# A recommender tower on eight cores: layer 2 with samples on partitions, layer 3 as a weighted sum on VectorE, and the last pieces of the second half cut in two

## The chip, the cores and the metric

One Trainium2 chip, all eight of its cores. The batch of 2048 samples is cut into eight shares of 256, one per core, and no core talks to another. The metric is the device time of the slowest core, in microseconds (us).

## The reference, cut to what matters

```python
# ids (2048, 26), 26 tables of 128 columns, dense features x (2048, 128)
e     = stack([tbl_f[ids[:, f]] for f in range(26)], axis=1)      # (2048, 26, 128)
sd    = einsum('bfd,bd->bf', e, x)                                # 26 products with x
pairs = einsum('bfd,bgd->bfg', e, e)[:, upper triangle]           # 325 pairs
h = concatenate([x, sd, pairs, x], axis=1)                        # (2048, 607)
h = maximum(h @ W_top1 + b_top1, 0)                               # 512
h = maximum(h @ W_top2 + b_top2, 0)                               # 256
y = h @ W_top3                                                    # (2048, 1)
```

## The kernel before, in words

Each core has 256 samples, held as two halves of 128 (`s` = 0 and 1). Ten small tables are looked up by one-hot matmuls (L551, L574). The other sixteen fields are gathered row by row: GpSimd issues 32 indirect DMAs (L333), four for each set of 32 samples (`rows`), with eight sets, four per half. TensorE transposes a set (`turn`, L585, four transposes into `ps_turn`), and ScalarE copies it into `ET` (L451), where each sample is a column of 27 features. `grams` (L601) then multiplies, four samples at a time, eight matmuls per set, `ET` by itself into `ps_gram`. VectorE copies two of the four diagonal blocks out (L381) and ScalarE the other two (L458), into `gram`, which is laid over the tables' buffer and is called `small_raw` in the rows.

When all grams of a half are out, DMAs bring strips of `gram` onto the partitions of `z`, the input of layer 1: SyncE (SP) issues them (L310), and for the second half ScalarE issues the chunks 1 and 2 (L474). Layer 1 starts with the dense part (L608, which needs x and weights alone) and adds four chunks of `z` (L616, 16 matmuls of 128x128). Both halves have their own bank of `ps_acc`. VectorE adds the bias and takes the ReLU of the four blocks (L384) into `h1`.

Before the change layer 2 has the outputs on partitions: two output blocks of 128, each four matmuls (L626) with the weights as the stationary operand, evicted with bias and ReLU into `h2` (L384 on VectorE; block 0 of the second half L462 on ScalarE). Layer 3 is two matmuls with one column of weights each (L638), giving one row of 128 results on partition 0, which ScalarE copies to `y`, 1x256 (L466). One DMA writes `y` (L313).

The order on each engine is written out by hand and every engine runs its own list in order. At the end of the program TensorE has: grams of set 6, turn of set 7, dense part of half 1, grams of set 7, layers 2 and 3 of half 0, then layers 1, 2 and 3 of half 1. All weights lie in one tensor `w_all`, loaded by one DMA on SP (L300) as soon as the rows of the first half's last set are in; the sum of the two dense parts (L403) is its first use. fp32 matmuls show as two records in the trace, so 16 matmuls are x32.

Of the kernel before, what the change touches and what calls it, by code (L numbers as in the profile page):

```python
# [7 lines left out]
P = 128  # L8
# [74 lines left out]
L2_BLOCKS = H2 // P  # L83
# [58 lines left out]
B1_AT = W3_AT + L2_BLOCKS  # L142
B2_AT = B1_AT + L1_BLOCKS
W_COLS = B2_AT + L2_BLOCKS


def lay_out_weights(w1, b1, w2, b2, w3):
# [7 lines left out]
def build(nc, x_t, ids, small, table, weights, out):  # L155
    with ExitStack() as ctx:
# [35 lines left out]
        b1_sb = w_all[:, B1_AT:B2_AT]  # L192
        b2_sb = w_all[:, B2_AT:W_COLS]
        h1 = sb("h1", [P, L1_BLOCKS, B])
        h2 = sb("h2", [P, L2_BLOCKS, B])
        y = sb("y", [1, B])
# [18 lines left out]
        starts_added = sem("starts_added")  # L215
        w_in = sem("w_in")
# [21 lines left out]
        turn_out = sem("turn_out")  # L238
        x_out = sem("x_out")
# [3 lines left out]
        z_in = [[sem(f"z_in{s}_{c}") for c in range(PAIR_CHUNKS)] for s in range(SUBS)]  # L243
        Z_LOADS = [len(strips) for strips in CHUNK_STRIPS]
        layer_1_done = sem("layer_1_done")
        layer_2_done = sem("layer_2_done")
        layer_3_done = sem("layer_3_done")
        h1_out = sem("h1_out")
        h2_out_act = sem("h2_out_act")
        h2_out_dve = sem("h2_out_dve")  # L250
# [3 lines left out]
        def gram_block(s, g, r):  # L254

            slot = (GRAMS * s + g) % GRAM_SLOTS * PER
            at = s * P + r * QUADS + g * PER
            return (gram[0:COLS, :, at:at + PER],
                    ps_gram[r * FPAD:r * FPAD + COLS, slot:slot + PER, r * COLS:(r + 1) * COLS].rearrange("i q j -> i j q"))


        def layer_1_bank(s, m):
            return ps_acc[:, s, m * P:(m + 1) * P]

        def layer_2_bank(s, m):
            return ps_turn[:, m, 0, :] if s == 0 else ps_gram[:, m * GROUP, :]

        def layer_3_bank(s):
            return ps_gram[0:1, PER + s, :]
# [13 lines left out]
        @block.sync  # L283
        def _(sp):
            sp.dma_start(ids_sb[:, :], ids).then_inc(ids_in, 16)
            for t in range(OH):
                if t >= TABLES_AHEAD:

                    sp.wait_ge(small_in[t - TABLES_AHEAD] if t > TABLES_AHEAD else first_in[1], 16)
                if t == 0:  # L290

                    for h in range(2):
                        half = slice(h * HALF * D, (h + 1) * HALF * D)
                        sp.dma_start(small_raw[:, t, half], small[t, :, half]).then_inc(first_in[h], 16)
                    continue
                sp.dma_start(small_raw[:, t, :], small[t, :, :]).then_inc(small_in[t], 16)
                if t == 1:
                    sp.dma_start(x_sb[:, :], x_t).then_inc(x_in, 16)
            sp.wait_ge(rows_in[0][GRAMS - 1], 16 * SET_GATHERS)
            sp.dma_start(w_all[:, :], weights).then_inc(w_in, 16)  # L300
            for s in range(SUBS):

                sp.wait_ge(gram_out_act, 2 * GRAMS * (s + 1))
                sp.wait_ge(gram_out_dve, 2 * GRAMS * (s + 1))
# [12 lines left out]
        def _(pool):  # L317
# [6 lines left out]
                               pattern=[[-1, P]], channel_multiplier=1).then_inc(consts, 1)  # L324

# [16 lines left out]
        def _(dve):  # L342
# [43 lines left out]
            def layer_1_out(s):  # L386
                dve.wait_ge(layer_1_done, s + 1)
                for m in range(L1_BLOCKS):
                    biased_relu(h1[:, m, s * P:(s + 1) * P], layer_1_bank(s, m), b1_sb[:, m:m + 1]).then_inc(h1_out, 1)

            def layer_2_out(s, m):
                dve.wait_ge(layer_2_done, L2_BLOCKS * s + m + 1)
                biased_relu(h2[:, m, s * P:(s + 1) * P], layer_2_bank(s, m), b2_sb[:, m:m + 1]).then_inc(h2_out_dve, 1)
# [12 lines left out]
            layer_1_out(0)  # L406
            gram_out(1, 2)
            gram_out(1, 3)
            layer_2_out(0, 0)
            layer_2_out(0, 1)  # L410
            layer_1_out(1)
            layer_2_out(1, 1)

        @block.scalar
        def _(act):
# [44 lines left out]
            def layer_2_out_last():  # L460
                act.wait_ge(layer_2_done, L2_BLOCKS + 1)
                act.activation(h2[:, 0, P:2 * P], layer_2_bank(1, 0), ACT.Relu, bias=b2_sb[:, 0:1]).then_inc(h2_out_act, 1)  # L462

            def layer_3_out():
                act.wait_ge(layer_3_done, SUBS)
                act.activation(y[:, :].rearrange("o (s b) -> o s b", s=SUBS), ps_gram[0:1, PER:PER + SUBS, :],  # L466
                               ACT.Copy).then_inc(y_done, 1)

            def strips_out():
                act.wait_ge(gram_out_act, 2 * GRAMS * SUBS)  # L470
                act.wait_ge(gram_out_dve, 2 * GRAMS * SUBS)
# [56 lines left out]
            turned_out(1, 3)  # L528
            gram_out(1, 3)
            strips_out()  # L530
            act.wait_ge(w_in, 16)
            layer_2_out_last()
            layer_3_out()

        @block.tensor
        def _(pe):
# [42 lines left out]
            def turn(s, g):  # L579
                n = GRAMS * s + g  # L580
                if n >= TURN_SLOTS:
                    pe.wait_ge(turn_out, n + 1 - TURN_SLOTS)
                pe.wait_ge(rows_in[s][g], 16 * SET_GATHERS)
                for k in range(SET_GATHERS):
                    last = pe.transpose(ps_turn[:, n % TURN_SLOTS, k, :], rows[:, n, k, :], ident[:, :])  # L585
                last.then_inc(turned, 1)

            def grams(s, g):
# [5 lines left out]
                pe.wait_ge(turn_out, n + 1)  # L594
                if n >= GRAM_SLOTS:
# [7 lines left out]
                last.then_inc(gram_done, 1)  # L603

            def layer_1_dense(s, blocks=range(L1_BLOCKS)):

                for m in blocks:
                    pe.matmul(layer_1_bank(s, m), w1_dense[:, m * P:(m + 1) * P], x_sb[:, s * P:(s + 1) * P],  # L608
                              start=(m == 0), stop=False)

            def layer_1(s):
                for c in range(PAIR_CHUNKS):
                    pe.wait_ge(z_in[s][c], 16 * Z_LOADS[c])
                    k = CHUNK_ROWS[c]
                    for m in range(L1_BLOCKS):
                        last = pe.matmul(layer_1_bank(s, m), w1_pairs[0:k, c, m * P:(m + 1) * P],  # L616
                                         z[0:k, c, s * P:(s + 1) * P],
                                         start=False, stop=(c == PAIR_CHUNKS - 1 and m == L1_BLOCKS - 1))
                last.then_inc(layer_1_done, 1)

            def layer_2(s):
                for m in range(L2_BLOCKS):
                    for c in range(L1_BLOCKS):
                        if m == 0:
                            pe.wait_ge(h1_out, L1_BLOCKS * s + c + 1)
                        last = pe.matmul(layer_2_bank(s, m), w2_sb[:, c, m * P:(m + 1) * P], h1[:, c, s * P:(s + 1) * P],  # L626
                                         start=(c == 0), stop=(c == L1_BLOCKS - 1))
                    last.then_inc(layer_2_done, 1)

            def layer_3(s):  # L630
                for c in range(L2_BLOCKS):
                    if s == 0:
                        pe.wait_ge(h2_out_dve, c + 1)
                    elif c == 0:
                        pe.wait_ge(h2_out_act, 1)
                    else:
                        pe.wait_ge(h2_out_dve, L2_BLOCKS + 1)
                    last = pe.matmul(layer_3_bank(s), w3_sb[:, c:c + 1], h2[:, c, s * P:(s + 1) * P],  # L638
                                     start=(c == 0), stop=(c == L2_BLOCKS - 1))
                last.then_inc(layer_3_done, 1)  # L640
# [37 lines left out]
            pe.wait_ge(turn_out, SETS)  # L678
            layer_2(0)
            pe.wait_ge(gram_out_act, 2 * GRAMS * SUBS)  # L680
            pe.wait_ge(gram_out_dve, 2 * GRAMS * SUBS)
            layer_3(0)
            layer_1(1)
            layer_2(1)
            layer_3(1)
# [38 lines left out]
```

## Time and profile before

| | us |
|---|---|
| median of 3 runs | 79.15 |
| lowest and highest of them | 78.0, 83.21 |
| the profiled execution's own time | 79.03 |
| its span on the slowest core (core 2), first to last instruction | 77.2 |
| spans of the eight cores | 73.9 to 77.2 |
| busy: TensorE, VectorE, ScalarE, GpSimd | 62.6, 37.0, 39.0, 44.6 |

The profiled execution has 1.8 us outside the span of its slowest core. Busy shares are means over a program with stages that have different limits: lookups until about 37 us, then grams and layer 1 of the first half beside the last gathers, and from about 60 us a chain in which engines take turns.

### The profile page before, as it was taken

How to read it: one execution, taken by the hardware profiler on the slowest of the kernel's cores; microseconds unless marked ns; L12 is line 12 of the kernel's file. 1: busy time of each engine (PE TensorE's matmuls, PEld its weight loads, DVE VectorE, ACT ScalarE, POOL GpSimd, SP SyncE). 2: the span in 40 equal slices, each digit the busy share in tenths (PEclk: the TensorE clock that was granted, in tenths of full speed). 3: DMA queues.
4: the chain of work that ended last, by engine and by line, in shares of the span. 5: the costliest groups of instructions: out<-in, count | busy, mean ns of one | idle time of the engine just before them, and what ended most of it. 6: DMA issues, size and time to landing. Idle time of an engine off the chain costs nothing.

```text
span 77.2 us, 1245 instructions; the slowest of 8 cores (73.9 to 77.2 us)
## 1 busy us (share of the span) xinstructions
PE 62.6 (81%) x471; PEld 57.4 (74%) x471; DVE 37.0 (48%) x82; ACT 39.0 (51%) x63; POOL 44.6 (58%) x64
## 2 busy tenths in 40 slices
PE   5929997668999988597791399997999979679790
PEld 4718896548979877596790399996999969279650
DVE  1299948997299799980033003360304405200510
ACT  6888549990799979955133053344530533000011
POOL 4477888888887888888878887888500000000000
PEclk9999999995599999999999965999999999999999
DMA  0979799788797784298996111225310000330000
GB/s 9 171 180 348 254 216 267 250 244 216 183 250 157 195 297 127 59 238 272 285 300 174 45 34 34 66 57 99 77 34 0 0 0 0 46 74 0 0 8 1
DMA packets 4085, 10.17 MB, mean 132 GB/s; under 512 B 997, under 2 KB 2030, under 8 KB 3950
## 3 DMA queue, kind: packets, MB, share of 16 engines
q1 hardware_dynamic: 2790, 7.87, 34.8%
q0 software_dynamic: 1024, 2.10, 13.4%
q10 hardware_dynamic: 264, 0.11, 1.0%
q8 instruction: 4, 0.07, 0.3%
q14 instruction: 3, 0.02, 0.1%
HBM read 9.62 MB, written 0.00 MB: 125 GB/s over the span
## 4 chain that ended last, share of the span: by engine, by line
POOL 36%; PE 30%; DMA 16%; issue 8%; ACT 5%; DVE 2%; SPq 0%
POOL rows L333 30%; PE ps_gram L601 16%; DMA rows<-table,ids_at 10%; PE ps_acc L616 10%; POOL pause L338 5%; DMA z<-small_raw 3%; PE ps_gram L626 3%; ACT ET L451 3%; DMA ids_sb<-ids 2%; ACT small_raw L458 2%; PE ps_turn L585 1%; DVE small_raw L381 1%; DVE h L384 1%; PE ps_gram L638 1%; ACT y L466 0%
## 5 line engine op out<-in xcount | busy, mean ns | idle before, releaser
L333 POOL DMA_INDIRECT rows<-table,ids_at x32 | 35.5, 1108 | 9.0 <-POOL pause L338 6.0
L574 PE MATMUL ps_acc<-one_hot_vector,parts 128*128 128x256 f32 x128 | 19.0, 305 | 2.2 <-DVE parts L375 0.7
L574 PEld LDWEIGHTS ps_acc<-one_hot_vector,parts 128*128 128x128 f32 x128 | 17.3, 208 | 3.2 <-ACT ET L445 1.6
L601 PE MATMUL ps_gram<-ET 128*122 128x104 f32 x128 | 16.3, 289 | 1.9 <-ACT ET L451 1.0
L601 PEld LDWEIGHTS ps_gram<-ET 128*122 128x122 f32 x128 | 15.7, 205 | 2.5 <-ACT ET L451 1.4
L381 DVE COPY small_raw<-ps_gram 26x208 f32<-26x208 f32 x16 | 5.8, 363 | 19.9 <-PE ps_gram L601 19.7
L370 DVE TENSOR_SCALAR one_hot_vector<-ids_off 128x512 fp32r<-128x512 f16 x32 | 14.2, 513 | 0.0
L458 ACT ACTIVATE small_raw<-ps_gram 26x208 f32<-26x208 f32 x16 | 5.4, 338 | 15.7 <-PE ps_gram L601 15.5
L375 DVE TENSOR_TENSOR parts<-small_raw,parts 128x1024 fp32r<-128x1024 f32 x9 | 10.8, 1217 | 4.2 <-ACT parts L421 4.2
L421 ACT ACTIVATE parts<-small_raw 128x1024 fp32r<-128x1024 f32 x9 | 9.6, 1061 | 5.1 <-DMA small_raw<-small 5.1
L451 ACT ACTIVATE ET<-ps_turn 128x512 f32<-128x512 f32 x8 | 8.8, 1096 | 3.0 <-PE ps_turn L585 2.9
L585 PE MATMUL ps_turn<-ident,rows 128*128 128x128 f32 x32 | 4.9, 275 | 4.4 <-DMA rows<-table,ids_at 4.4
L616 PE MATMUL ps_acc<-z,w_all 128*128 128x128 f32 (+2 forms) x64 | 7.6, 276 | 1.0 <-DMA z<-small_raw 1.0
L616 PEld LDWEIGHTS ps_acc<-z,w_all 128*128 128x128 f32 (+2 forms) x64 | 7.3, 192 | 1.2 <-DMA z<-small_raw 1.2
L338 POOL MEMSET pause<- 128x256 f32 x22 | 8.0, 364 | 0.0
L585 PEld LDWEIGHTS ps_turn<-ident,rows 128*128 128x128 f32 x32 | 3.6, 142 | 4.9 <-issue 3.6
L445 ACT ACTIVATE ET<-ps_acc 128x256 f32<-128x256 f32 x10 | 6.3, 626 | 1.7 <-PE ps_acc L574 1.7
L384 DVE TENSOR_SCALAR h<-ps_acc,w_all 128x128 f32<-128x128 f32 x8 | 2.3, 345 | 8.5 <-PE ps_acc L616 8.5
L551 PE MATMUL ps_acc<-one_hot_first,small_raw 128*128 128x256 f32 x16 | 3.7, 386 | 1.4 <-DVE one_hot_first L359 1.4
L462 ACT ACTIVATE h<-ps_gram,w_all 128x128 f32<-128x128 f32 x1 | 0.4, 367 | 8.5 <-PE ps_gram L626 8.5
L551 PEld LDWEIGHTS ps_acc<-one_hot_first,small_raw 128*128 128x128 f32 x16 | 3.0, 190 | 2.0 <-DMA small_raw<-small 1.6
L427 ACT ACTIVATE one_hot_scalar<-ids_off,minus_chunk 128x256 fp32r<-128x256 f16 x8 | 3.4, 494 | 0.0
(42 smaller groups left out, 41.3 us busy)
## 6 DMA issues: line engine op xcount, KB each, us to landing
small_raw<-small SPq DMA_DIRECT2D x9, 512.0 KB, 5.7
w_all<-weights SPq DMA_DIRECT2D x1, 2052.0 KB, 10.8
small_raw<-small SPq DMA_DIRECT2D x2, 256.0 KB, 4.6
rows<-table,ids_at POOLq DMA_INDIRECT x32, 4.6
z<-small_raw SPq DMA_DIRECT2D x3, 64.0 KB, 2.6
x_sb<-x_t SPq DMA_DIRECT2D x1, 128.0 KB, 5.7
z<-small_raw SPq DMA_DIRECT2D x2, 50.0 KB
z<-small_raw ACTq DMA_DIRECT2D x1, 64.0 KB, 3.4
```

What stands on the lines that cost most here:

```text
L333: pool.indirect_dma_start(out=rows[:, GRAMS * s + g, k, :], out_offset=None, in_=table, in_offset=bass.IndirectOffsetOnAxis(ap=ids_at[:, n ...
L338: pool.memset(pause[:, :], 0.0).then_inc(paused, 1)
L370: dve.tensor_scalar(one_hot_vector[:, k % PAIR_SLOTS, :, c, :], ids_off[:, t:t + 2, :], float(c), None, ALU.is_equal).then_inc(one_hot_vec ...
L375: dve.tensor_tensor(parts[:, (t - 1) % PART_SLOTS, 1, :], small_raw[:, t, :], parts[:, (t - 1) % PART_SLOTS, 0, :], ALU.subtract).then_inc ...
L421: act.activation(parts[:, (t - 1) % PART_SLOTS, 0, :], small_raw[:, t, :], ACT.Copy).then_inc(part_hi, 1)
L451: act.activation(ET[:, s, g * PER:(g + 1) * PER, :, 1 + OH:FEATURES].rearrange("d q r f -> d f r q"), ps_turn[:, n % TURN_SLOTS, :, :].rea ...
L458: act.activation(*gram_block(s, g, r), ACT.Copy).then_inc(gram_out_act, 1)
L551: last = pe.matmul(ps_acc[:, 0, 0:B], small_raw[:, 0, c * D:(c + 1) * D], one_hot_first[:, c, :], start=(c == 0), stop=(c == CHUNKS - 1))
L574: last = pe.matmul(ps_acc[:, t % 2, 0:B], parts[:, (t - 1) % PART_SLOTS, part, c * D:(c + 1) * D], one_hot, start=(c + part == 0), stop=(p ...
L585: last = pe.transpose(ps_turn[:, n % TURN_SLOTS, k, :], rows[:, n, k, :], ident[:, :])
L601: last = pe.matmul(ps_gram[0:GRAM_ROWS, n % GRAM_SLOTS * PER + q, 0:QUAD * COLS], rows_used, quad[:, :, 1:FEATURES], start=True, stop=True)
L616: last = pe.matmul(layer_1_bank(s, m), w1_pairs[0:k, c, m * P:(m + 1) * P], z[0:k, c, s * P:(s + 1) * P], start=False, stop=(c == PAIR_CHU ...
```

## The change

1. The last set's transposes go two into each of the two slots of `ps_turn`; ScalarE copies the first two out and VectorE the other two, 128x256 each. The turn waits until the slot of set 6 is out.
2. The last set's grams signal after four matmuls and after eight; both engines copy blocks of 26x104 instead of 26x208, twice as many.
3. Layer 1 of the second half lies in two banks: its blocks 0 and 1 in bank 1, blocks 2 and 3 in bank 0, which the first half used. Blocks 0 and 1 signal two matmuls before the others. VectorE evicts 0 and 1, ScalarE 2 and 3. The dense part of half 1 waits until the first half's blocks are out.
4. Layer 2 has samples on partitions: `h1` is the stationary operand and 256 columns of weights move, four matmuls of 128x256, after one matmul of one partition that puts the bias in place (a row of ones times `b2`). `b2` is a tensor of its own, 1 KB, loaded by SP after the fourth table; the row of ones is a memset on GpSimd, ahead of its wait for the ids.
5. Layer 3 is one VectorE instruction per half: ReLU of the bank, times the weights, with the sum over the 256 columns as its accumulator output. The layer 3 weights are repeated on all partitions, so `w_all` has 4356 columns instead of 4104. `h2`, its evictions, the layer 3 matmuls and the copy of `y` are gone.
6. `y` is one column of 128 partitions per half. SP writes each half with a DMA of its own, 128 pieces of 4 bytes, instead of one row of 1 KB.

```diff
-               w3.reshape(L2_BLOCKS, P).T, b1.reshape(L1_BLOCKS, P).T, b2.reshape(L2_BLOCKS, P).T]
+               np.broadcast_to(w3.reshape(1, H2), (P, H2)), b1.reshape(L1_BLOCKS, P).T]
...
-            sp.wait_ge(y_done, 1)
-            sp.dma_start(out.rearrange("b o -> o b"), y[:, :]).then_inc(y_out, 16)
-            sp.wait_ge(y_out, 16)
+            for s in range(SUBS):
+                sp.wait_ge(y_done, s + 1)
+                sp.dma_start(out[s * P:(s + 1) * P, :], y[:, s:s + 1]).then_inc(y_out, 16)
+            sp.wait_ge(y_out, 16 * SUBS)
...
+            def layer_3(s):
+
+                dve.wait_ge(layer_2_done, s + 1)
+                dve.scalar_tensor_tensor(weighted[:, s, :], layer_2_bank(s), 0.0, w3_sb[:, :], ALU.max, ALU.mult,
+                                         accum_out=y[:, s:s + 1]).then_inc(y_done, 1)
...
+            def last_turned_out():
+                act.wait_ge(turned, SETS)
+                act.activation(*last_turn_half(0), ACT.Copy).then_inc(turn_out, 1)
+
+            def layer_1_out_last():
+                act.wait_ge(layer_1_done, SUBS + 1)
+                for m in range(L1_BLOCKS // 2, L1_BLOCKS):
+                    act.activation(h1[:, m, P:2 * P], layer_1_bank(1, m), ACT.Relu, bias=b1_sb[:, m:m + 1]).then_inc(h1_out_act, 1)
...
-                last.then_inc(gram_done, 1)
...
+                    if q == PER - 1 or (n == LAST and q == PER // 2 - 1):
+                        last.then_inc(gram_done, 1)
...
+            def layer_2_bias(s):
+
+                pe.matmul(layer_2_bank(s), one_row[:, :], b2_sb[:, :], start=True, stop=False)
...
+                    last = pe.matmul(layer_2_bank(s), h1[:, c, s * P:(s + 1) * P], w2_sb[:, c, :],
+                                     start=False, stop=(c == L1_BLOCKS - 1))
+                last.then_inc(layer_2_done, 1)
```

TensorE's list from the last set's turn to the end of the program, before the change (L585 turn, L608 dense part, L601 grams, L626 layer 2, L638 layer 3, L616 layer 1):

```order
L585 MATMUL ps_turn<-ident,rows 128x128 x4
L608 MATMUL ps_acc<-x_sb,w_all 128x128 x4
L601 MATMUL ps_gram<-ET 122x104 x8
L626 MATMUL ps_turn<-h,w_all 128x128 x8
L638 MATMUL ps_gram<-h,w_all 1x128 x2
L616 MATMUL ps_acc<-z,w_all 128x128 x16
L626 MATMUL ps_gram<-h,w_all 128x128 x8
L638 MATMUL ps_gram<-h,w_all 1x128 x2
```

The same stretch of TensorE's list after it (L673 the bias row, L683 layer 2, L665 layer 1):

```order
L629 MATMUL ps_turn<-ident,rows 128x128 x4
L657 MATMUL ps_acc<-x_sb,w_all 128x128 x4
L647 MATMUL ps_gram<-ET 122x104 x8
L673 MATMUL ps_turn<-b_sb,one_row 128x256
L683 MATMUL ps_turn<-w_all,h 128x256 x4
L673 MATMUL ps_turn<-b_sb,one_row 128x256
L665 MATMUL ps_acc<-z,w_all 128x128 x16
L683 MATMUL ps_turn<-w_all,h 128x256 x4
```

Both layer 2 stages have half as many matmuls of twice the width, the two bias rows lie ahead of layer 1, and nothing of layer 3 is left on TensorE.

VectorE's list from the first half's layer 1 blocks to the end, before (L381 gram blocks, L384 bias and ReLU):

```order
L384 TENSOR_SCALAR h<-ps_acc,w_all 128x128 x4
L381 COPY small_raw<-ps_gram 26x26x8 x4
L384 TENSOR_SCALAR h<-ps_turn,w_all 128x128 x2
L384 TENSOR_SCALAR h<-ps_acc,w_all 128x128 x4
L384 TENSOR_SCALAR h<-ps_gram,w_all 128x128
```

and after (L417 half of the last turn, L413 the halved gram blocks, L427 layer 3):

```order
L407 TENSOR_SCALAR h<-ps_acc,w_all 128x128 x4
L404 COPY small_raw<-ps_gram 26x26x8 x2
L417 COPY ET<-ps_turn 128x8x4x8
L413 COPY small_raw<-ps_gram 26x26x4 x4
L427 SCALAR_TENSOR_TENSOR weighted,y<-ps_turn,w_all 128x256
L407 TENSOR_SCALAR h<-ps_acc,w_all 128x128 x2
L427 SCALAR_TENSOR_TENSOR weighted,y<-ps_turn,w_all 128x256
```

VectorE has taken over half of the last turn and all of layer 3, and has two layer 1 blocks less.

## Rows read from the trace of the kernel before

**Rows 1.** Spans and mean granted TensorE clock, the two slowest cores
```profile
core 2: 77.2 us, clock 0.956
...
core 5: 76.0 us, clock 0.978
```

**Rows 2.** Chain that ended last, core 2: start us, us, what
```profile
35.92 7.67 DMA rows<-table,ids_at
...
60.65 0.34 ACT small_raw L458
...
61.37 1.05 ACT ET L451
...
62.46 1.97 PE ps_gram L601 x16
...
64.45 0.36 DVE small_raw L381
...
65.28 2.67 DMA z<-small_raw
...
71.87 0.36 DVE h L384
...
72.28 2.17 PE ps_gram L626 x16
...
74.47 0.36 DVE h L384
...
74.88 0.39 PE ps_gram L638 x2
...
75.30 0.37 ACT y L466
```

**Rows 3.** Timeline, core 2: start, us, instruction, idle before it, releaser
```profile
58.96 1.13 DVE L384 TENSOR_SCALAR h<-ps_acc,w_all 128x128 f32<-128x128 f32 x4 [3.25 <-PE ps_acc L616]
...
60.88 1.06 PE L608 MATMUL ps_acc<-x_sb,w_all 128*128 128x128 f32 x8
...
68.00 3.84 PE L616 MATMUL ps_acc<-z,w_all 128*128 128x128 f32 x32 [0.95 <-DMA z<-small_raw]
71.87 1.13 DVE L384 TENSOR_SCALAR h<-ps_acc,w_all 128x128 f32<-128x128 f32 x4 [5.26 <-PE ps_acc L616]
...
75.69 0.29 SPq L313 DMA_DIRECT2D out<-y  x1
```

**Rows 4.** Waits of SP's queue, core 2: us in total, times, longest
```profile
SPq L156 <- DMA out<-y: 0.8, 1, 0.8
```

**Rows 5.** Groups by shape, core 2: count, busy us, mean ns, idle before
```profile
L445 ACT ACTIVATE ET<-ps_acc 128x256 f32<-128x256 f32 x10 | 6.3, 626 | 1.7 <-PE ps_acc L574 1.7
...
L551 PE MATMUL ps_acc<-one_hot_first,small_raw 128*128 128x256 f32 x16 | 3.7, 386 | 1.4 <-DVE one_hot_first L359 1.4
...
L355 DVE TENSOR_SCALAR ids_off<-ps_turn,minus_first 128x256 f16<-128x256 f32 x1 | 0.5, 484 | 0.7 <-PE ps_turn L542 0.7
```

**Rows 6.** DMA issues, core 2: count, KB each, median us from issue to landing
```profile
w_all<-weights SPq DMA_DIRECT2D x1, 2052.0 KB, 10.8
...
z<-small_raw ACTq DMA_DIRECT2D x1, 64.0 KB, 3.4
ids_sb<-ids SPq DMA_DIRECT2D x1, 42.0 KB, 1.9
```

**Rows 7.** Timeline of core 2 around the rows of the second half's first set
```profile
31.67 0.33 SPq L300 DMA_DIRECT2D w_all<-weights  x1
...
43.73 0.63 PE L585 MATMUL ps_turn<-ident,rows 128*128 128x128 f32 x4 [2.96 <-DMA rows<-table,ids_at]
44.20 6.92 PE L601 MATMUL ps_gram<-ET 128*122 128x104 f32 x48
```

**Rows 8.** Timeline of core 5, the same place
```profile
43.32 0.63 PE L585 MATMUL ps_turn<-ident,rows 128*128 128x128 f32 x4 [2.63 <-DMA rows<-table,ids_at]
43.78 5.26 PE L601 MATMUL ps_gram<-ET 128*122 128x104 f32 x48
```

More of the change, by code:

```diff
@@ L82 @@
 L1_BLOCKS = H1 // P
-L2_BLOCKS = H2 // P
 F32 = mybir.dt.float32
@@ L141, with lay_out_weights, build @@
 W3_AT = W2_AT + L1_BLOCKS * H2
[L142 to L147, printed above, removed]
+B1_AT = W3_AT + H2
+W_COLS = B1_AT + L1_BLOCKS
+def lay_out_weights(w1, b1, w2, w3):
     by_part = [lay_out_w1(w1).transpose(1, 0, 2).reshape(P, (PAIR_CHUNKS + 2) * H1),
                w2.reshape(L1_BLOCKS, P, H2).transpose(1, 0, 2).reshape(P, L1_BLOCKS * H2),
-               w3.reshape(L2_BLOCKS, P).T, b1.reshape(L1_BLOCKS, P).T, b2.reshape(L2_BLOCKS, P).T]
+               np.broadcast_to(w3.reshape(1, H2), (P, H2)), b1.reshape(L1_BLOCKS, P).T]
     return np.concatenate(by_part, axis=1)
-def build(nc, x_t, ids, small, table, weights, out):
+def build(nc, x_t, ids, small, table, weights, b2, out):
     with ExitStack() as ctx:
@@ L246, in build, with gram_block, layer_1_opens, layer_1_closes @@
         layer_2_done = sem("layer_2_done")
-        layer_3_done = sem("layer_3_done")
         h1_out = sem("h1_out")
-        h2_out_act = sem("h2_out_act")
-        h2_out_dve = sem("h2_out_dve")
+        h1_out_act = sem("h1_out_act")
         y_done = sem("y_done")
         y_out = sem("y_out")
[L254 to L259, printed above, removed]
-        def layer_1_bank(s, m):
[L263 to L269, printed above, removed]
+        def gram_block(s, g, r, first=0, count=PER):
+            slot = (GRAMS * s + g) % GRAM_SLOTS * PER + first
+            at = s * P + r * QUADS + g * PER + first
+            return (gram[0:COLS, :, at:at + count],
+                    ps_gram[r * FPAD:r * FPAD + COLS, slot:slot + count, r * COLS:(r + 1) * COLS].rearrange("i q j -> i j q"))
+        def layer_1_bank(s, m):
+            bank = 0 if s == 0 or m >= L1_BLOCKS // 2 else 1
+            return ps_acc[:, bank, m * P:(m + 1) * P]
+        def layer_1_opens(s, m):
+            return m == 0 or (s == 1 and m == L1_BLOCKS // 2)
+        def layer_1_closes(s, m):
+            return m == L1_BLOCKS - 1 or (s == 1 and m == L1_BLOCKS // 2 - 1)
+        def layer_2_bank(s):
+            return ps_turn[:, s, 0:H2 // P, :].rearrange("p k n -> p (k n)")
+        LAST = SETS - 1
+        def last_turn_bank(k):
+            return ps_turn[:, LAST % TURN_SLOTS if k < SET_GATHERS // 2 else (LAST + 1) % TURN_SLOTS, k, :]
+        def last_turn_half(h):
+            k = h * SET_GATHERS // 2
+            f = 1 + OH + k * SET_FIELDS
+            slot = LAST % TURN_SLOTS if h == 0 else (LAST + 1) % TURN_SLOTS
+            return (ET[:, SUBS - 1, (GRAMS - 1) * PER:, :, f:f + SET_FIELDS * SET_GATHERS // 2].rearrange("d q r f -> d f r q"),
+                    ps_turn[:, slot, k:k + SET_GATHERS // 2, :].rearrange("d k (f r q) -> d (k f) r q", f=SET_FIELDS, q=PER))
         def spread_of(t):
@@ L405, in _ @@
             gram_out(1, 1)
-            layer_1_out(0)
+            layer_1_out(0, range(L1_BLOCKS))
             gram_out(1, 2)
[L408 to L412, printed above, removed]
+            last_turned_out()
+            gram_out_last()
+            layer_3(0)
+            layer_1_out(1, range(L1_BLOCKS // 2))
+            layer_3(1)
         @block.scalar
@@ L458, in gram_out, with gram_out_last, last_turned_out @@
                     act.activation(*gram_block(s, g, r), ACT.Copy).then_inc(gram_out_act, 1)
[L460 to L467, printed above, removed]
+            def gram_out_last():
+                for half in range(2):
+                    act.wait_ge(gram_done, SETS + half)
+                    for r in (2, 3):
+                        act.activation(*gram_block(SUBS - 1, GRAMS - 1, r, half * PER // 2, PER // 2),
+                                       ACT.Copy).then_inc(gram_out_act, 1)
+            def last_turned_out():
+                act.wait_ge(turned, SETS)
[4 more added lines that the diff above has]
+                    act.activation(h1[:, m, P:2 * P], layer_1_bank(1, m), ACT.Relu, bias=b1_sb[:, m:m + 1]).then_inc(h1_out_act, 1)
             def strips_out():
-                act.wait_ge(gram_out_act, 2 * GRAMS * SUBS)
-                act.wait_ge(gram_out_dve, 2 * GRAMS * SUBS)
+                act.wait_ge(gram_out_act, GRAMS_OUT[1])
+                act.wait_ge(gram_out_dve, GRAMS_OUT[1])
                 for c in BY_ACT:
@@ L583, in turn @@
                 pe.wait_ge(rows_in[s][g], 16 * SET_GATHERS)
+                if n == LAST:
+                    pe.wait_ge(turn_out, LAST)
                 for k in range(SET_GATHERS):
-                    last = pe.transpose(ps_turn[:, n % TURN_SLOTS, k, :], rows[:, n, k, :], ident[:, :])
+                    bank = last_turn_bank(k) if n == LAST else ps_turn[:, n % TURN_SLOTS, k, :]
+                    last = pe.transpose(bank, rows[:, n, k, :], ident[:, :])
                 last.then_inc(turned, 1)
@@ L602, in grams, with layer_1_dense @@
                                      quad[:, :, 1:FEATURES], start=True, stop=True)
-                last.then_inc(gram_done, 1)
-            def layer_1_dense(s, blocks=range(L1_BLOCKS)):
-                for m in blocks:
+                    if q == PER - 1 or (n == LAST and q == PER // 2 - 1):
+                        last.then_inc(gram_done, 1)
+            def layer_1_dense(s):
+                if s == 1:
+                    pe.wait_ge(h1_out, L1_BLOCKS)
+                for m in range(L1_BLOCKS):
                     pe.matmul(layer_1_bank(s, m), w1_dense[:, m * P:(m + 1) * P], x_sb[:, s * P:(s + 1) * P],
-                              start=(m == 0), stop=False)
+                              start=layer_1_opens(s, m), stop=False)
             def layer_1(s):
@@ L717 @@
     table = given("table", np.concatenate(tables, axis=0))
-    weights = given("weights", lay_out_weights(*[np.asarray(inputs[n]) for n in ("W_top1", "b_top1", "W_top2", "b_top2", "W_top3")]))
+    weights = given("weights", lay_out_weights(*[np.asarray(inputs[n]) for n in ("W_top1", "b_top1", "W_top2", "W_top3")]))
+    b2 = given("b2", np.asarray(inputs["b_top2"]).reshape(1, H2))
     out = nc.dram_tensor("out", (B, 1), F32, kind="ExternalOutput").ap()
-    build(nc, x_t, ids, small, table, weights, out)
+    build(nc, x_t, ids, small, table, weights, b2, out)
     in_maps = [{**arrays, **{name: parts[c] for name, parts in shares.items()}} for c in range(CORES)]
```

78 lines of the change are left out of this document (40 added, 38 removed).

## The prediction, made before the changed kernel ran

> **What bounds the kernel now.** I read four views. First the spans of the cores: the time is that of core 2, 77.2 us of a reported 79.03, with core 5 at 76.0 behind it [rows 1]. Second the chain that ended last: from 60.65 us on every piece is short and hands over to another engine, with nothing beside it that would be late next [rows 2]. In that tail the share of an engine's busy time means nothing; each piece taken out of the chain is taken out of the time, unless the next one was waiting for something else. All cores run the same tail, so what it gains arrives whichever core is slowest. Third the timeline of the tail, for what overlaps [rows 3], and the wait of SP's queue for the last DMA [rows 4]. Fourth the middle: on core 2 TensorE sat 2.96 us before the turn of the second half's first set, and on core 5 2.63 us, both for gathered rows [rows 7, 8]. From there on the chain of core 2 has no wait for a transfer until the strips at 65.28, so a microsecond lost at 43.7 is lost at the end.
>
> **Last turn in halves.** Before: ScalarE's first gram block starts at 60.65, the turn's eviction runs 61.37 to 62.42 and the grams start at 62.46 [rows 2]. After, ScalarE copies 128x256 in the same place. The trace has that shape from another PSUM bank to `ET`: 0.63 us mean [rows 5]. So 61.37 + 0.63 + 0.04 = 62.04. VectorE's half is no later: its gram blocks end at about 61.4, and 256 elements from PSUM took it 0.48 [rows 5]. TensorE is free, since the dense part ends at 61.94 [rows 3]. Gain 1.05 - 0.63 = **0.42 us**; bounds 0 (the copy costs the same for half the work) and 0.48, where 61.94 of the dense part stops it. The two added waits cost nothing: the turn's is for the eviction of set 6, which the grams of set 6 ahead of it waited for too, and the dense part's is for the first half's blocks, out at 60.09 where it starts at 60.88 [rows 3]. TensorE runs in order, so if either were late, the grams behind would be as late.
>
> **Last grams in halves.** TensorE's 1.97 us stay. The first half's copies run under the second half's matmuls. Behind the last matmul there are two copies of 104 elements instead of 208. VectorE: the first of its two took 0.36 at 208 elements [rows 2]. What an element costs it: 0.48 at 256 [rows 5] against 0.36 for the 128-element piece [rows 2] is about 1 ns, so each copy loses 0.10 us. Gain **0.20 us**; bounds 0 (all fixed cost) and 0.37 (all proportional). The strips are issued so much earlier, their 2.67 us stay.
>
> **Layer 2 of the first half** moves to four matmuls of 256 columns and two bias rows, between grams and layer 1. Two records of 256 columns are two times 107 ns at 2.4 GHz by the pace of the layer 1 records (3.84 us for 32 records of 128 columns; 0.11 each and some 0.3 for the first one's filling [rows 3]), so 0.22 a record and 0.44 a matmul; the 256-column fp32 matmuls of the first lookup agree: 3.7 us for eight with a stall among them [rows 5]. Six take 2.65 us, from about 63.8 to 66.6. The strips land at 65.28 - 0.62 + 2.67 = 67.3, so this stays under them, with 0.7 us to spare (before: 0.95 us idle [rows 3]). Cost nothing; without that cover the two bias rows would cost 0.88.
>
> **Layer 1 and 2 of the second half.** Before, from the end of layer 1 (71.85) to the end of layer 2 (74.45) pass 2.60 us: 0.02 + 0.36 for the first block on VectorE, 0.04, and 2.17 for eight matmuls [rows 2, 3]. After, blocks 0 and 1 are done two matmuls (0.45 us) before the end, so the first `h1` block is ready at -0.45 + 0.02 + 0.36 = -0.07 against the end of layer 1: that wait is gone. Blocks 2 and 3 on ScalarE are ready at about +0.4 and +0.7, while TensorE wants them at +0.9 and +1.3. Four matmuls of 0.44 and the 0.28 us that a stream's first one costs (3.84 - 32 x 0.111) make 2.04. So 2.60 becomes about 2.0, gain **0.60 us**; bounds 0.4 (VectorE's two blocks late by a wait) and 0.8 (no gap at all between the layers).
>
> **Layer 3.** Before: 0.36 + 0.04 + 0.39 + 0.02 + 0.37 from layer 2's end to `y`, with the handover 1.22 us [rows 2]. After: one instruction over 128x256 from PSUM. Nearest row: 0.48 [rows 5]. Gain 1.22 - 0.50 = **0.72 us**; bounds 0.45 (two elements' time for each, 256 x 1 ns more) and 0.8. The accumulator output is in no row of this trace. The Trainium skill (VectorE: DVE Perf Modes, Two Vector instructions with no wait between them) states that an operation with an accumulator output is two instructions, the second one reading the accumulator. Four blocks of 128 elements took 1.13 us on VectorE [rows 3], 0.26 apart, of which 0.13 is not elements; a second instruction would cost about that, and the time would be 0.13 later than by the sum below, 78.5.
>
> **The output DMA.** Before: issued at 75.69, 0.29 to issue, 0.8 until it is seen to have landed [rows 3, 4], so 1.09 us for one row of 1 KB. After: 128 pieces of 4 bytes from 128 partitions. The trace has no such DMA. A DMA of 128 short rows with nothing beside it, the ids', took 1.9 us [rows 6]; strips of 128 rows of 512 bytes took 2.67 [rows 2] to 3.4 [rows 6] with others beside them. Below: the same 1.09. I take the ids' row, nearest in number of pieces and in load: **+0.8 us**, bounds 0 and 2.3. The first half's write is issued at about 66.7 and is over long before.
>
> The Trainium skill (DMA: Bandwidth & Descriptors, Specifications) speaks against this edit: under 512 bytes a transfer becomes a read-modify-write. No row here shows a short write to HBM; the rule is the mechanism of the third rival below.
>
> **The weights.** 4356 columns instead of 4104 is 6.1% more. The DMA is issued at 31.67 and lands after 10.8 us [rows 6, 7], at 42.5, and its first use at 50 is far off. But it shares the DMA engines with the gathers: the last gather of set (1,0) was issued at 35.92 and landed 7.67 us later [rows 2], against 1.9 to 3.4 us for the other DMAs of many short rows [rows 6], and that is what TensorE waited for on both slowest cores [rows 7, 8]. 6.1% of 10.8 us is 0.66; the part that moves bytes is less. **+0.5 us**, bounds 0 and 0.66. `b2` (1 KB) and the memset lie under SP's waits for the tables and GpSimd's wait for the ids: nothing; if the memset were bare, 0.2.
>
> **Sum.** -0.42 - 0.20 - 0.60 - 0.72 = -1.94; +0.8 + 0.5 = +1.3; together -0.64 us. 79.03 - 0.64 = 78.4. The profiled run stands 0.12 under the median of the runs, so against 79.15 this is 0.9% less.
>
> **Rivals.**
> - *The tail's gain stays whole.* The 128 pieces land like one row and the gathers do not notice the weights. For it: the pieces carry 512 bytes in all, and TensorE's wait may be for the gathers' own backlog. Against it: the ids' 1.9 us and the 7.67 us of a gather issued under the weights' DMA. 79.03 - 1.94 = 77.1.
> - *The halves are not cheaper.* A copy costs the same for half the elements: then 0.62 us of the gain is missing, 79.0. For it: VectorE's 128 and 208 elements both took 0.36 [rows 2]. Against it: 0.63 against 1.05 on ScalarE.
> - *Slower: the last write.* The last DMA's 4-byte pieces go slowly, and nothing follows under which they could hide. It turns the sum at 1.94 - 0.5 = 1.44 us over the present 1.09, that is if the write takes more than 2.5 us from its issue. At the dearest strips' 3.4 us it gives 79.03 - 1.94 + 0.5 + 2.31 = 79.9.
> - A longer wait at 43.7 could also bring the low clock: after 2.96 us of idling core 2's 48 gram records took 6.92 us, core 5's after 2.63 us 5.26 [rows 7, 8], and core 2's clock is the lower one [rows 1]. 1.66 us on core 5 would give it 76.0 + 1.66 - 0.64 = 77.0, about where core 2 was before, 78.8 as a time. It moves the result only by 0.4 and I count it within the forecast.
>
> **How the numbers follow.** Forecast (part of the gain given back) 0.46, its own range 77.7 to 79.2; whole gain 0.25; halves not cheaper 0.12; slow last write 0.17. Two per cent of 79.15 is 1.6 us, about what a measurement of this kernel can tell from no change. Faster by more (under 77.6): most of the second case and a tail of the first, 0.26. Slower by more (over 80.7): a last write of over 4 us, or it together with a lost core, 0.07. Within: 0.67. The range reaches from the whole gain with its terms at their good bounds, 76.9, to the slow write at 80.0, and leaves 0.1 out at either end.
>
> **What would show it.** In the chain after: grams of set 7 starting 1.38 us behind the first gram block at 60.65 instead of 1.81; from the last gram matmul to the strips' issue 0.65 instead of 0.85; layer 1's end to layer 2's end 2.0; one VectorE piece of about 0.5 before the last DMA; from that DMA's issue to the end 0.8 longer. In the middle: the weights' DMA 11.3 to 11.5 us to landing, and the turn of set (1,0) about 0.5 later on the cores that wait there. The prediction is wrong if the last write is as quick as the present one, if it takes over 2.5 us, or if another core's wait for rows decides the time.

## The result, and the profile after

The changed kernel takes 94.09 us (median of six runs, 89.81 to 98.15), the kernel before 80.77 in as many runs beside it. The ratio is 1.149, 95% interval 1.105 to 1.192. I had forecast 78.4 us in a range of 76.9 to 80.0: wrong in sign, and far outside the range. The profiled execution took 89.81 us; the medians include executions in which the cores of one die were slowed, the ratios leave those out.

Spans and mean granted clock of the fastest and the slowest core of that execution:

```profile
core 4: 81.2 us, clock 0.926
...
core 7: 88.0 us, clock 0.947
```

In it even the fastest core is slower than the slowest one was [rows 1]. The chain that ended last, core 7 (start us, us, what), from the last grams on:

```profile
63.20 1.94 PE ps_gram L647 x16
...
65.16 0.25 DVE small_raw L413
...
67.20 7.98 DMA z<-small_raw
...
75.22 3.68 PE ps_acc L665 x16
78.90 1.74 PE ps_turn L683 x8
...
80.67 0.42 DVE weighted L427
```

The strips' piece, 2.67 us in [rows 2], is 7.98. The timeline of the same core (start, us, instruction, idle before it and releaser) shows where:

```profile
67.70 0.42 DVE L427 SCALAR_TENSOR_TENSOR weighted<-ps_turn,w_all 128x256 f32<-128x256 f32 x1 [2.01 <-PE ps_turn L683]
68.05 0.08 DVE L427 DVE_READ_ACCUMULATOR weighted<-ps_turn,w_all 128x1 f32 x1
68.16 13.31 SPq L334 DMA_DIRECT2D out<-y  x2
...
68.50 2.05 PE L665 MATMUL ps_acc<-z,w_all 128*128 128x128 f32 x16 [0.21 <-DMA z<-small_raw]
...
75.22 3.68 PE L665 MATMUL ps_acc<-z,w_all 96*128 96x128 f32 x16 [4.67 <-DMA z<-small_raw]
```

Layer 1 starts on time, at 68.50, does two chunks, and then waits 4.67 us for the third chunk of strips. Before, it ran its 3.84 us without a break [rows 3]. The new thing beside it is the first half's output write, issued at 68.16 (the 13.31 of its row run from the first write's issue to the second's). The strips that are late were not issued behind it: ScalarE issued the last of them from 67.20 to 68.32, so it had begun about 1 us earlier. The DMA issues (KB each, us to landing) and the wait of SP's queue for its last DMA:

```profile
w_all<-weights SPq DMA_DIRECT2D x1, 2178.0 KB, 12.3
...
out<-y SPq DMA_DIRECT2D x2, 0.5 KB, 6.8
```

```profile
SPq L154 <- DMA out<-y: 6.1, 1, 6.1
```

A write of 512 bytes in all takes 6.8 us to land (the mean of core 7's two, 6.5 and 7.2; 6.5 to 8.0 over all cores), where the row of 1 KB took 1.09 [rows 3, 4]. It is paid twice: once at the end, and once through the strips. The busy time of the engines in three stretches (us; PE, PEld, DVE, ACT, POOL busy, granted clock, DMA share, GB/s) tells what kind of wait that is:

```profile
66.00:70.00 4.00, 3.79 (x23) 2.93 (x22) 0.43 (x2) 0.00 (x0) 0.00 (x0) 1.00 0.40 58
70.00:75.00 5.00, 0.55 (x5) 0.36 (x4) 0.00 (x0) 0.00 (x0) 0.00 (x0) 1.00 0.00 0
75.00:82.00 7.00, 5.41 (x24) 4.85 (x24) 1.04 (x4) 0.63 (x2) 0.00 (x0) 0.76 0.00 0
```

From 70.55 on TensorE waits for a transfer while this core's DMA engines move nothing. The strips' bytes are through by then: the five DMAs of strips carry 226 KB, and 58 GB/s over the 4 us before 70 are 232 KB. What is missing until 75.18 is the report that they have landed. After the wait the granted clock is 0.76 for the stretch, that is part of it at 1.2 GHz and part at 2.4, and the last 16 records of layer 1 take 3.68 us instead of the 2.05 of the first 16.

### The profile page after: what moved, and what is told of

Its sections match the earlier page's. It is cut to its first block, busy times and chain, and to the rows that moved or that the text cites. A ratio compares the mean times of both kernels' runs of the same rounds, so it can differ in the third digit from the quotient of the medians.

```text
span 88.0 us, 1212 instructions; the slowest of 8 cores (81.2 to 88.0 us)
## 1 busy us (share of the span) xinstructions
PE 64.9 (74%) x451; PEld 58.2 (66%) x451; DVE 37.1 (42%) x84; ACT 38.8 (44%) x65; POOL 45.9 (52%) x65
## 4 chain that ended last, share of the span: by engine, by line
POOL 32%; PE 25%; DMA 21%; issue 7%; ACT 3%; ACTq 2%; DVE 1%; DVEq 0%
POOL rows L356 27%; PE ps_gram L647 13%; DMA z<-small_raw 9%; DMA rows<-table,ids_at 9%; PE ps_acc L665 8%; POOL pause L361 5%; DMA ids_sb<-ids 3%; PE ps_turn L683 2%; PE ps_turn L629 2%; ACTq L516 2%; ACT small_raw L493 2%; ACT ET L486 1%; ACT ET L504 1%; DVE small_raw L413 1%; DVE weighted L427 0%
## 5 line engine op out<-in xcount | busy, mean ns | idle before, releaser
L356 POOL DMA_INDIRECT rows<-table,ids_at x32 | 36.6, 1145 | 8.7 <-POOL pause L361 6.0
L615 PE MATMUL ps_acc<-one_hot_vector,parts 128*128 128x256 f32 x128 | 17.6, 290 | 2.1 <-DVE parts L398 0.7
L615 PEld LDWEIGHTS ps_acc<-one_hot_vector,parts 128*128 128x128 f32 x128 | 15.9, 191 | 3.5 <-ACT ET L480 2.2
L665 PE MATMUL ps_acc<-z,w_all 128*128 128x128 f32 (+2 forms) x64 | 9.5, 314 | 4.9 <-DMA z<-small_raw 4.9
L398 DVE TENSOR_TENSOR parts<-small_raw,parts 128x1024 fp32r<-128x1024 f32 x9 | 10.8, 1219 | 4.6 <-ACT parts L456 4.6
L665 PEld LDWEIGHTS ps_acc<-z,w_all 128*128 128x128 f32 (+2 forms) x64 | 8.9, 224 | 5.5 <-DMA z<-small_raw 5.5
L404 DVE COPY small_raw<-ps_gram 26x208 f32<-26x208 f32 x14 | 5.1, 363 | 16.7 <-PE ps_gram L647 16.5
L486 ACT ACTIVATE ET<-ps_turn 128x512 f32<-128x512 f32 x7 | 7.8, 1109 | 3.9 <-PE ps_turn L629 3.8
L592 PE MATMUL ps_acc<-one_hot_first,small_raw 128*128 128x256 f32 x16 | 5.8, 538 | 0.9 <-DVE one_hot_first L382 0.9
L592 PEld LDWEIGHTS ps_acc<-one_hot_first,small_raw 128*128 128x128 f32 x16 | 4.4, 284 | 2.1 <-DMA small_raw<-small 1.1
L683 PE MATMUL ps_turn<-w_all,h 128*128 128x256 f32 x16 | 3.9, 388 | 0.0
```

The source lines that it names most:

```text
L356: pool.indirect_dma_start(out=rows[:, GRAMS * s + g, k, :], out_offset=None, in_=table, in_offset=bass.IndirectOffsetOnAxis(ap=ids_at[:, n ...
L398: dve.tensor_tensor(parts[:, (t - 1) % PART_SLOTS, 1, :], small_raw[:, t, :], parts[:, (t - 1) % PART_SLOTS, 0, :], ALU.subtract).then_inc ...
L486: act.activation(ET[:, s, g * PER:(g + 1) * PER, :, 1 + OH:FEATURES].rearrange("d q r f -> d f r q"), ps_turn[:, n % TURN_SLOTS, :, :].rea ...
L592: last = pe.matmul(ps_acc[:, 0, 0:B], small_raw[:, 0, c * D:(c + 1) * D], one_hot_first[:, c, :], start=(c == 0), stop=(c == CHUNKS - 1))
L615: last = pe.matmul(ps_acc[:, t % 2, 0:B], parts[:, (t - 1) % PART_SLOTS, part, c * D:(c + 1) * D], one_hot, start=(c + part == 0), stop=(p ...
```

## The experiments

Three theories. A: writes to HBM in many small pieces complete slowly, and what lands behind them is reported late. B: the strips are late by themselves. C: the larger weights are to blame.

**Both writes at the end.**

```diff
-            for s in range(SUBS):
-                sp.wait_ge(y_done, s + 1)
+            sp.wait_ge(y_done, SUBS)
+            for s in range(SUBS):
                 sp.dma_start(out[s * P:(s + 1) * P, :], y[:, s:s + 1]).then_inc(y_out, 16)
```

> The changed kernel with one edit: SP issues both halves' output writes only when the second half's y is there, so no 4-byte piece is on its way while the strips travel. Theory A (the pieces' writes to HBM are slow to complete, and what lands behind them on the same DMA engines lands late): TensorE's wait of 4.7 us inside the second half's layer 1 goes to under 0.3, the low clock behind it goes too, and only the last write's 6 to 7 us stay; slowest core about 82 us, time about 84, ratio to before 1.04 to 1.07. Theory B (the strips on ScalarE's queue are late by themselves, as they are now issued beside the halved gram blocks): the wait stays at 3 to 5 us and the ratio at about 1.15. Theory C (the 6.1% larger weights make the loss): nothing changes in the tail, ratio 1.15.

Measured: 90.07 us, ratio 1.119 (1.106 to 1.133). Seven cores have no wait inside layer 1 any more, which speaks for A and against B and C. But A had promised 1.04 to 1.07, and this interval overlaps that of the changed kernel. On another core, 7, SP waited 13.9 us for the last write. Core 2 still waited for strips, although its own writes were not issued before 82.76:

```profile
75.45 3.78 PE L665 MATMUL ps_acc<-z,w_all 96*128 96x128 f32 x16 [3.44 <-DMA z<-small_raw]
```

**First write after the strips have landed.**

```diff
                 sp.wait_ge(y_done, s + 1)
+                if s == 0:
+                    for c in range(PAIR_CHUNKS):
+                        sp.wait_ge(z_in[1][c], 16 * Z_LOADS[c])
                 sp.dma_start(out[s * P:(s + 1) * P, :], y[:, s:s + 1]).then_inc(y_out, 16)
```

> The changed kernel with one edit: SP issues the first half's output write only when all strips of the second half have landed. The write then has some 10 us under layer 1 and layer 2 to complete. Theory A: as in the run with both writes last, no long wait in layer 1, the last write still 6 to 7 us from issue to landing, ratio to before 1.03 to 1.06. Theory B: wait of 3 to 5 us stays, ratio about 1.15. If the late completion is caused by the two writes following each other instead, the last write alone would take about 2 us here and the ratio would be under 1.0.

Measured: 92.52 us median, the kernel before beside it 80.59, where A had forecast a ratio of 1.03 to 1.06. Six cores show no wait and have spans of 77.2 to 86.6 us; two do wait, and this is core 2:

```profile
65.86 2.05 PE L668 MATMUL ps_acc<-z,w_all 128*128 128x128 f32 x16 [0.22 <-DMA z<-small_raw]
...
74.43 3.78 PE L668 MATMUL ps_acc<-z,w_all 96*128 96x128 f32 x16 [6.52 <-DMA z<-small_raw]
74.53 0.37 SPq L337 DMA_DIRECT2D out<-y  x1
```

It waits 6.52 us before it has issued any piece of its own. The next version, in which no core writes such pieces, has no such wait on any core, so pieces of other cores are enough. Which core's, the trace cannot say, since the cores' records have no common time.

**The output as two rows of 512 bytes.** Everything else as changed:

```diff
+            pe.wait_ge(y_done, SUBS)
+            pe.matmul(ps_gram[0:SUBS, 0, :], y[:, :], ident[:, :], start=True, stop=True).then_inc(y_turned, 1)
...
+            dve.wait_ge(y_turned, 1)
+            dve.tensor_copy(y_rows[:, :], ps_gram[0:SUBS, 0, :]).then_inc(y_rows_done, 1)
...
+            sp.dma_start(out.rearrange("(s b) o -> s (b o)", s=SUBS), y_rows[:, :]).then_inc(y_out, 16)
```

> The changed kernel with the 4-byte pieces gone: TensorE turns y (128x2) by the identity into two rows of 128, VectorE copies them out, and one DMA at the end writes two pieces of 512 bytes. All else as changed. Theory A: layer 1 waits under 0.3 us, the last DMA takes about 1.1 us as before, layer 3 costs 0.42 + 0.09 + 0.04 + 0.39 + 0.02 + 0.28 = 1.24 against 1.22 before, so what stays is the gain of the halves and of layers 1 and 2, about 1.1 to 1.2 us, less up to 0.6 for the weights: ratio 0.985 to 1.0. Theory C (the weights cost much): ratio 1.05 or more with the turn of the second half's first set waiting over 5 us.

Measured: 80.85 us against 80.59 (medians); a second series has 80.52 against 81.02, ratio 0.989 (0.982 to 0.996). The whole loss is gone. No core waits more than 0.24 us for strips. Core 7 of this version makes a clean pair with core 7 of the changed kernel, since both start their second-last pair of gram copies at 61.7. Its timeline:

```profile
61.72 0.70 ACT L497 ACTIVATE small_raw<-ps_gram 26x208 f32<-26x208 f32 x2 [3.92 <-PE ps_gram L651]
...
68.51 3.84 PE L669 MATMUL ps_acc<-z,w_all 128*128 128x128 f32 x32 [0.21 <-DMA z<-small_raw]
...
74.37 0.42 DVE L429 SCALAR_TENSOR_TENSOR weighted<-ps_turn,w_all 128x256 f32<-128x256 f32 x1 [1.83 <-PE ps_turn L687]
...
75.28 0.28 DVE L451 COPY y_rows<-ps_gram 2x128 f32<-2x128 f32 x1 [0.47 <-PE ps_gram L735]
75.58 0.29 SPq L336 DMA_DIRECT2D out<-y_rows  x1
```

It ends at 77.2, the changed kernel's at 88.0. Of the 10.8 us, 4.7 are the strips' wait; 7.33 against 2.83 from layer 3's start to the end make 4.5; and the remaining 1.6 fall on layers 1 and 2 behind the wait, at the low clock. The strips' bytes moved at the same time in both. This is the last stretch with traffic, in the changed kernel and in this version; from 70 to 75 both show a DMA share of 0.00:

```profile
69.00:70.00 1.00, 1.00 (x11) 1.00 (x11) 0.00 (x0) 0.00 (x0) 0.00 (x0) 1.00 0.26 30
```

```profile
69.00:70.00 1.00, 1.00 (x11) 1.00 (x11) 0.00 (x0) 0.00 (x0) 0.00 (x0) 1.00 0.18 31
```

**Is it the number of pieces, HBM, their size, or where they lie?** Probes on the version with two rows: at the place of the first half's write, one DMA of 128 pieces whose target alone differs. Nothing reads the targets.

```diff
+            sp.wait_ge(y_done, 1)
+            sp.dma_start(TARGET, y[:, 0:1]).then_inc(early_in, 16)
```

TARGET is a column in SBUF, then scratch in HBM with the pieces side by side, then 512 bytes apart; in the fourth, 128 pieces of 512 bytes of `weighted`.

> The version whose output goes out as two rows of 512 bytes, with one probe added: at the moment at which the changed kernel writes the first half's column, the same 128 pieces of 4 bytes are copied to another column in SBUF (result not used). If the number of small pieces is the cause, the probe takes 6 to 7 us to land and the strips of this core are late by 1 to 5 us; if the write to HBM is the cause, it lands in about 2 us and the strips are on time, time as without the probe.

> The same probe with its 128 pieces of 4 bytes written side by side to 512 bytes of scratch in HBM. By the theory that short writes to HBM are slow to complete and hold up what lands behind them: 6 to 7 us to landing, and TensorE waits 1 to 5 us for strips inside layer 1, a span of 80 to 84 us; by any theory that blames the last write or the 128x1 source, no wait.

> The same probe, the 128 pieces of 4 bytes each written to a 512-byte row of its own in scratch HBM. If what is slow is that all pieces fall into the same 512 bytes and are worked off one after another (6.5 us over 128 is 50 ns each), this lands in about 2 us and nothing waits. If every short write is slow by itself, it takes 5 to 7 us as the pieces side by side do, and the strips are late.

> The same probe with 128 pieces of 512 bytes, each a full row of scratch HBM (64 KB in all, from the weighted values). If size below 512 bytes is the cause: about 2 to 2.7 us to landing, strips late by under 0.5 us. If any write to HBM by many pieces is slow or holds up the strips: 5 us or more and a wait in layer 1.

Measured, the probe's row on each one's slowest core (the last number is us to landing), in that order:

```profile
early<-y SPq DMA_DIRECT2D x1, 0.5 KB, 2.1
```

```profile
scratch<-y SPq DMA_DIRECT2D x1, 0.5 KB, 11.9
```

```profile
scratch<-y SPq DMA_DIRECT2D x1, 0.5 KB, 2.0
```

```profile
scratch<-weighted SPq DMA_DIRECT2D x1, 64.0 KB, 2.3
```

Times: 81.03, 93.82, 80.38 and 78.77 us (medians of three, two, one and one runs), with 81.69 for a single run of the kernel before. Only pieces side by side in HBM are slow: 8.4 to 13.6 us on the eight cores, and the strips wait 5.9 to 11.0 us on all of them. The same 4 bytes each in a 512-byte row of their own land in 2.0 us and delay nothing. That speaks against the explanation by size alone.

Two more distances, 64 and 16 bytes:

> The probe with 128 pieces of 4 bytes, 64 bytes apart in scratch HBM, so eight of them fall into each 512 bytes. If pieces queue behind each other only within one unit of 64 bytes or less: 2 us to landing and no late strips, as 512 bytes apart. If the unit is 512 bytes: at 8 pieces in each, about 0.4 us more than 2. If the whole span of 8 KB is one region that is worked off piece by piece, 6 us or more.

> The probe with the 128 pieces of 4 bytes 16 bytes apart in scratch HBM, so four share each 64 bytes (side by side 16 do, 64 bytes apart none). If what matters is how many pieces share 64 bytes: between 2 and 10 us to landing, 3 to 5. If the unit is smaller than 64 bytes (16 or 32): nearer to 2.

Measured, again on each one's slowest core:

```profile
scratch<-y SPq DMA_DIRECT2D x1, 0.5 KB, 1.9
```

```profile
scratch<-y SPq DMA_DIRECT2D x1, 0.5 KB, 2.8
```

Over the eight cores, 64 bytes apart: 1.9 to 2.2 us. 16 bytes apart: 2.1 to 3.0 us, and one core waits 0.44 us for strips. So four pieces in 64 bytes cost up to 1 us and sixteen, in the probe above, 6 us and more; the step lies between 16 and 4 bytes of distance.

**The write alone, in the kernel before.**

```diff
+            sp.wait_ge(h2_out_dve, 1)
+            sp.dma_start(scratch[:, :], h2[:, 0, 0:1]).then_inc(early_in, 16)
             sp.wait_ge(y_done, 1)
```

> The kernel before with one DMA added: when the first half's h2 block is out, one column of it goes to scratch HBM, 128 pieces of 4 bytes side by side; nothing else is changed and nothing reads them. If such a write by itself makes the loss: strips of the second half late by 3 to 10 us, ratio 1.1 to 1.17. If it needs the changed kernel's tail: ratio under 1.02.

Measured: 92.92 us, ratio 1.160 (1.135 to 1.185). On its slowest core:

```profile
67.77 2.05 PE L621 MATMUL ps_acc<-z,w_all 128*128 128x128 f32 x16 [0.97 <-DMA z<-small_raw]
...
79.30 2.93 PE L621 MATMUL ps_acc<-z,w_all 96*128 96x128 f32 x12 [9.48 <-DMA z<-small_raw]
```

(The view ends at 82, so the second row has 12 of its 16 records.) On the eight cores the write took 8.2 to 15.1 us to land and the strips' wait was 5.0 to 11.3 us. 512 bytes that nobody reads, in the old kernel, make a loss as large as the whole change did. The new layers 2 and 3 and the halves are not needed for it.

**The weights.** Once without the repeated layer 3 weights (they come as a row with `b2`, and TensorE spreads them by the row of ones), once the kernel before with 252 unused columns, and the two-rows version again:

```diff
+            pe.matmul(ps_acc[:, 1, 0:H2], one_row[:, :], b2_w3[:, H2:], start=True, stop=True).then_inc(w3_spread, 1)
...
+            dve.tensor_copy(w3_sb[:, :], ps_acc[:, 1, 0:H2]).then_inc(w3_out, 1)
```

```diff
-W_COLS = B2_AT + L2_BLOCKS
+PAD_COLS = 252
+W_COLS = B2_AT + L2_BLOCKS + PAD_COLS
```

> The version with two rows of output, and the layer 3 weights no longer in the big weights tensor: they come with the bias in a DMA of 2 KB and TensorE spreads them over the partitions with one matmul by the row of ones, in its idle time behind the second grams; VectorE copies them out. The weights' DMA is then 4100 columns, 4 fewer than before. If the 6.1% of weights are what takes back the tail's gain of 1.1 us: 10 to 11 us to landing, 1.0 to 1.2 us faster than before, ratio 0.985 to 0.99. If they cost nothing: the ratio of the version with the repeated weights, 1.00.

> The kernel before with one edit: 252 unused columns at the end of the weights tensor, so that its DMA is as large as in the changed kernel. If the weights cost 0.5 us as predicted, ratio 1.006; if they take back the whole tail, 1.012 to 1.015; if nothing, 1.00. To landing 0.5 to 1.5 us longer.

> The version with two rows of output again, on the same chip as the two weights runs. Its tail, from the turn of the last set to the end, stays at 15.6 us against 16.8 before; the ratio 0.99 to 1.00.

Measured ratios to the kernel before, in one series: 0.985 (0.977 to 0.994), 1.001 (0.993 to 1.010) and 0.989 (0.982 to 0.996). The differences point to 0.1 to 0.3 us for the weights; the intervals take in nothing as well as the forecast 0.5, and the padded kernel's ends at 0.8. Not resolved; that they take back the whole tail is not borne out. One sign of a cost is in the traces: on the cores that wait for the rows of the second half's first set, the wait is 2.3 to 5.1 us in the two series of the two-rows version and 1.5 to 2.2 with the small weights.

**The rows made on VectorE.** On top of the small weights, one block transpose of `y` instead of the matmul and the copy, and two DMAs of four pieces of 128 bytes:

```diff
+            dve.transpose(y_rows[:, :], y[:, :]).then_inc(y_rows_done, 1)
...
+                sp.dma_start(out[s * P:(s + 1) * P, :].rearrange("(k j) o -> k (j o)", j=32), y_rows[s:P:32, :]).then_inc(y_out, 16)
```

> The version with the small weights, and its output put in rows by VectorE instead of TensorE: one 32x32 block transpose of y gives four rows of 32 values per half, written by two DMAs of four pieces of 128 bytes. The matmul and the copy out of PSUM (0.04 + 0.39 + 0.02 + 0.28 us) give way to one VectorE instruction of 0.1 to 0.2 us: 0.5 us faster than the version with two rows of 512 bytes, ratio to before 0.975 to 0.98, if four pieces in 512 bytes cost nothing. If any pieces that share 512 bytes are slow, the last write takes 0.2 us or more beyond the 1.1 us and the gain is gone.

Measured: 79.65 us, ratio 0.989 (0.982 to 0.996). Core 2:

```profile
73.26 0.21 DVE L461 STREAM_TRANSPOSE y_rows<-y 128x32 f32<-128x32 f32 x1
73.50 1.17 SPq L340 DMA_DIRECT2D out<-y_rows  x2
```

The transpose is cheap and wins 0.5 us: from layer 3's start to the DMA's issue it is 0.71 us, with the matmul and the copy 1.21. But issuing the two DMAs takes 1.17 us and the wait behind it is 1.0, together 2.17 against the 1.09 of a single row. From layer 3's start to the end every core takes 3.3 us, against 2.7 to 2.8 with the small weights and two rows: more is given back than was won. The version with two rows and small weights has the lowest ratio, 1.5% under the kernel before, though the intervals of these versions overlap.

## Why the prediction was wrong, step by step

- **Last turn in halves**, predicted 0.42. From the gram copies to the grams 63.20 - 61.71 = 1.49 instead of 1.81: 0.32. ScalarE's half was 0.61 as forecast. VectorE's took 0.59, not 0.48, from 62.50 to 63.09; the two ended within 0.04 us of each other. The missing 0.10 is behind them: the grams start 0.14 after ScalarE's end, where I had put 0.04.
- **Last grams in halves**, predicted 0.20. The copies took 0.25 and 0.27, strips issued 0.64 behind the last gram matmul instead of 0.85. Met.
- **Layer 2 of the first half** under the strips: it and the bias rows took 3.2 us (65.05 to 68.29) instead of 2.65, with 0.21 to spare instead of 0.7. Hidden, but more tightly than I had said. (The start of 63.8 in that forecast should have been 64.0 by its own sum, 62.04 + 1.97.)
- **Layers 1 and 2 of the second half**, predicted 0.60, end of layer 1 to end of layer 2 about 2.0. In the two-rows version 72.35 to 74.35: met, where nothing delayed layer 1.
- **Layer 3**, predicted 0.72. The instruction took 0.42 us, the accumulator read 0.08, mostly within the first: from the start of layer 3 to the issue of the write behind it pass 0.46 us (67.70 to 68.16), where I had 0.50. Met. The Trainium skill (VectorE: DVE Perf Modes, Two Vector instructions with no wait between them) counts an operation that also writes out its accumulator as two instructions, and the trace agrees, with DVE_READ_ACCUMULATOR as a row of its own.
- **The tail's gain**: in the two-rows version 61.72 to 77.2 is 15.5 us against 60.65 to 77.2 before [rows 1, 2], 1.1 us less with layer 3 at its old price (1.21 from its start to the DMA, 1.22 before). My 1.94 less the 0.72 of layer 3 were 1.22.
- **The output DMA**: the step that failed. "I take the ids' row, nearest in number of pieces and in load: +0.8 us, bounds 0 and 2.3." On core 7 the last write took 6.5 us to land, +5.4 (over all cores both writes took 6.5 to 8.0). All my rows of many pieces wrote into SBUF, and pieces into SBUF indeed landed in 1.9 to 2.1 us; the price of pieces side by side in HBM could not be read from them. I named the slow last write as a rival and priced it at the dearest strips.
- **"The first half's write is issued at about 66.7 and is over long before"**: the second half of the same failure, and the larger part of the loss. I put it at nothing, since nobody waits for that write, and did not ask what else was on its way at the time. The strips were: their wait of 4.67 us and the low clock behind it made 6.3 of the 10.8 us of core 7.
- **The weights**, predicted +0.5: the runs leave 0 to 0.8.
- **The clock**: I had expected a fall after the wait for rows in the middle, as in the kernel before. It came: on core 7 of the changed kernel the turn behind a wait of 3.42 us took 1.09 us at 44.95, against 0.63 on core 2 before [rows 7], and the two-rows version has the same 1.09 at 44.82, so it explains none of the difference. The second fall, in the tail, stood behind a wait that I had excluded.

The rival of the slow last write had the right direction and the wrong size: 79.9 us at the dearest strips' 3.4. The Trainium skill (DMA: Bandwidth & Descriptors, Specifications) states that under 512 bytes a transfer becomes a read-modify-write. Being that short is not what costs here: pieces of 4 bytes, 64 or 512 bytes apart, land in 1.9 to 2.2 us. Whether a read-modify-write has a part in the slow case, no run here shows.

## What to carry to other kernels

Do not let a column of single values go to neighbouring addresses in HBM; turn it into a row first, here for 0.75 us of TensorE and VectorE, and write few long pieces with one DMA. And cost an early, "hidden" transfer by what completes behind it, not by its own end: look for the waits for all other DMAs that are on their way with it, those issued shortly before it too. Take the price of a transfer from a row of another one only if the target memory and the distance between the pieces are the same.

## What the runs showed that I had not expected

- 128 pieces of 4 bytes into 512 neighbouring bytes of HBM take 5.6 to 15.1 us over all runs and cores; 16 bytes apart 2.1 to 3.0; 64 bytes apart 1.9 to 2.2; into SBUF 1.9 to 2.1. In every run all eight cores wrote such pieces, so whether one core alone would be as slow is not tested. The steps fit with pieces that meet in one small unit of memory being worked off one after another; the unit itself and how it works were not measured.
- Transfers between SBUF and SBUF that are on their way with such a write complete late although the core's DMA engines are idle (share 0.00 from 70 to 75 us). The Trainium skill (DMA: Bandwidth & Descriptors, Queues, rings and completion order) states that the increment which reports a DMA lands only after every earlier write of the same DMA engine. The changed kernel's trace agrees, with bytes through by 70 and the report at 75.18; that this ordering is the cause is not shown, and the cores in the next point waited without an earlier piece of their own.
- The delay reaches other cores: in the run with the first write behind the strips, cores 2 and 5 waited 6.52 and 5.13 us before they had written a piece, and core 2 of the run with both writes last 3.44. With no such write on any core, in the two-rows version, no core waits more than 0.24. By which path one core's pieces hold up another core's strips stays open.
